# Halving the value products of a windowed attention on GpSimd before the output projection

**Profiler page.** One profiled execution on the slowest core, in us unless ns is written; L12 is line 12 of the kernel. 1 busy time (PEld: TensorE's weight loads), 2 busy tenths in 40 slices (PEclk: granted clock), 3 DMA queues, 4 the chain that ended last, 5 costly groups with the idle time before them and its releaser, 6 DMA issues.

```text
span 948.1 us, 20540 instructions
## 1 busy us (share of the span) xinstructions
PE 845.4 (89%) x7905; PEld 547.3 (58%) x7905; DVE 751.6 (79%) x1078; ACT 258.5 (27%) x469; POOL 242.1 (26%) x298
## 2 busy tenths in 40 slices
PE   5779999999999999999999896999999469999996
PEld 1455666566566556646556663777777355555552
DVE  5688888888988888888888756488884268888873
ACT  1121212112112121211212111445444224544451
POOL 2011011111111111111110124355662234444421
PEclk9799999999999999999999997999999869999999
DMA  6021011101101110110100033455553333323210
GB/s 234 1 67 68 14 55 66 55 11 66 66 0 66 66 45 21 66 33 0 33 22 1 12 129 95 155 162 160 169 160 133 119 91 88 109 89 100 89 44 34
DMA packets 32079, 71.04 MB, mean 75 GB/s; under 512 B 6128, under 2 KB 6256, under 8 KB 31792
## 3 DMA queue, kind: packets, MB, share of 16 engines
q1 hardware_dynamic: 25424, 49.88, 15.0%
q0 software_dynamic: 6320, 20.71, 7.7%
q10 hardware_dynamic: 304, 0.01, 0.0%
HBM read 49.88 MB, written 20.71 MB: 74 GB/s over the span
## 4 chain that ended last, share of the span: by engine, by line
PE 62%; DVE 23%; issue 6%; POOL 4%; ACT 2%; DMA 1%; DVEq 1%; POOLq 0%; ACTq 0%
PE ps L1148 57%; PE ps L1152 5%; DVE w_exp L786 4%; DVE w_exp L756 4%; DVE stats L717 3%; DVE X L1052 2%; POOL rstd L413 2%; POOL veps L410 2%; DVE X L796 1%; DVE X L792 1%; DVE work L734 1%; ACT w_exp L689 1%; DVE w_exp L1103 1%; DVE w_exp L1113 1%; DVE w_exp L1109 1%
## 5 line engine op out<-in xcount | busy, mean ns | idle before, releaser
L1148 PE MATMUL ps<-w_exp,work 128*32 128x256 f32 (+1 forms) x1494 | 204.5, 408 | 9.0 <-DVE w_exp L756 8.2
L786 DVE TENSOR_TENSOR w_exp<-ps,work 128x1024 f32<-128x1024 f32 x128 | 152.9, 1218 | 31.7 <-PE ps L1148 31.6
L1148 PE MATMUL ps<-w_exp,w_att 64*64 64x256 f32 (+1 forms) x2080 | 144.2, 391 | 11.4 <-ACT w_exp L689 11.4
L756 DVE TENSOR_TENSOR w_exp<-work 128x1024 f32<-128x1024 f32 (+1 forms) x96 | 146.5, 1569 | 5.2 <-ACT work L549 5.2
L1148 PEld LDWEIGHTS ps<-w_exp,work 128*32 128x32 f32 (+1 forms) x1494 | 112.9, 136 | 61.0 <-DVE w_exp L756 34.8
L1148 PEld LDWEIGHTS ps<-work,w_shared 128*128 128x128 f32 x1024 | 118.9, 195 | 12.7 <-issue 12.7
L1148 PE MATMUL ps<-work,w_shared 128*128 128x128 f32 x1024 | 125.1, 281 | 0.0
L1148 PE MATMUL ps<-work 32*128 32x256 f32 (+1 forms) x1152 | 91.8, 392 | 28.3 <-DVE w_exp L786 24.0
L410 POOL TENSOR_SCALAR veps<-mv 128x1 f32<-128x1 f32 x64 | 26.1, 407 | 353.0 <-DVE mv L722 353.0
L1148 PEld LDWEIGHTS ps<-w_exp,w_att 64*64 64x64 f32 (+1 forms) x2080 | 78.0, 135 | 59.1 <-issue 21.9
L1148 PEld LDWEIGHTS ps<-work 32*128 32x128 f32 (+1 forms) x1152 | 63.8, 188 | 72.1 <-issue 67.8
(11 more groups left out here) (147 smaller groups left out, 994.4 us busy)
## 6 DMA issues: line engine op xcount, KB each, us to landing
y_slots<-work SPq DMA_DIRECT2D x47, 256.0 KB, 2.3
ctx_t<-in_ctx SPq DMA_DIRECT2D x32, 256.0 KB, 2.6
w_exp<-in_w_gu SPq DMA_DIRECT2D x16, 512.0 KB, 3.7
X<-in_x SPq DMA_DIRECT2D x16, 256.0 KB, 4.0
w_exp<-in_w_dn SPq DMA_DIRECT2D x16, 256.0 KB, 4.2
x_rows<-work SPq DMA_DIRECT2D x16, 256.0 KB, 2.0
out<-w_exp SPq DMA_DIRECT2D x16, 256.0 KB, 2.0
w_shared<-in_w_sgu SPq DMA_DIRECT2D x1, 2048.0 KB, 9.1
```

Of the source, the lines that this page charges most:

```text
L756: dve.tensor_tensor(zr[slot][:, at * T:(at + nw) * T].rearrange("p (w t) -> p w t", w=nw), q.unsqueeze(1).broadcast_to([P, nw, T]), window ...
L786: dve.tensor_tensor(half_slot(n).rearrange("p (w c t) -> p c w t", w=GW, c=4), ps[:, bank:bank + 2, :].rearrange("p b (h w t) -> p (b h) w ...
L1148: return pe.matmul(out, lhsT, rhs, start=start, stop=stop, **kw)
```

**Old kernel.**

- measured, median of 3: 949.95 us (949.25 to 952.53)
- profiled execution: 949.86 us, span 948.1 us
- PE busy: 845.4 us, 89%
- DVE busy: 751.6 us, 79%
- ACT busy: 258.5 us, 27%
- POOL busy: 242.1 us, 26%
- chain that ended last: PE 62%, DVE 23%, issue 6%, POOL 4%
- stretch 100 to 500 us (first layer): PE 376.81, DVE 353.85, ACT 74.14, POOL 57.64 us of 400

**Computes.**

```python
# layer 0: windowed cross attention over T=512, 8 heads of 8 channels, window 16
q = Wq @ layernorm(x) + bq;  k = Wk @ ctx + bk;  v = Wv @ ctx + bv   # per batch, 64 x 512
dots[h,t,w] = sum_d q[h,d,t] * k[h,d,t+w-8] * 8**-0.5
attn = softmax(dots, axis=w)
out[h,d,t] = sum_w attn[h,t,w] * v[h,d,t+w-8]
x = x + tanh(g_xattn[0]) * (Wo @ out + bo)
# then: 16 experts with top-2 router and a shared expert; layer 1: channel attention, dequantised linear
x = x + tanh(g_ffn[0]) * (moe(layernorm(x)) + shared(layernorm(x)))
x = x + tanh(g_xattn[1]) * attention1(layernorm(x), ctx)
x = x + tanh(g_ffn[1]) * (layernorm(x) @ dequant(qweight, lut4).T + bias)   # 4 bits where the row norm is at most 64, else 8
```

**Change tried.** After each of the first six `av` steps GpSimd adds the second half of the product (two windows, 128 x 512) to the first, in place. `out_step` of these six waits for that sum and multiplies two windows in place of four; the other two steps stay. On TensorE the steps stand in another order around the spread rounds. `add_ffn` and `count` on GpSimd come behind the adds. The router's small operations on VectorE, which stood between `av(0)` and `av(3)`, come before `av(0)`.

```diff
+PAIRED = 6
+            def add_pairs():
+                for n in range(PAIRED):
+                    z = half_slot(n)
+                    pool.wait_ge(s.av_read, n + 1)
+                    pool.tensor_tensor(z[:, 0:SLOT // 4], z[:, 0:SLOT // 4], z[:, SLOT // 4:SLOT // 2],
+                                       ALU.add).then_inc(s.pairs_added, 1)
...
                 if after:
                     root()
+                add_pairs()
                 if before2:
-                    pool.wait_ge(s.bc_done, ROUNDS * i + 1)
                     add_ffn(i - 2)
...
                     copy_logits(i - 1)
+                    top_logits(i - 1)
                 sum_exps(i)
...
                     up_in(i - 1)
+                    top_experts(i - 1)
+                    expert_numbers(i - 1)
+                    mark_experts(i - 1)
                 for n in range(STEPS):
                     av(i, n)
-                    if before and n < 4:
-                        (top_logits, top_experts, expert_numbers, mark_experts)[n](i - 1)
...
             def out_step(n):
                 par = n % 2
-                for w in range(GW):
+                if n < PAIRED:
+                    pe.wait_ge(s.pairs_added, n + 1)
+                    if n == PAIRED - 1:
+                        pe.sem_clear(s.pairs_added)
+                else:
+                    pe.wait_ge(s.av_read, n + 1)
+                    if n == STEPS - 1:
+                        pe.sem_clear(s.av_read)
+                last_w = GW // 2 if n < PAIRED else GW
+                for w in range(last_w):
...
-                for n in range(STEPS):
-                    pe.wait_ge(s.av_read, n + 1)
-                    if n == STEPS - 1:
-                        pe.sem_clear(s.av_read)
-                    if n % 2 == 0 and n // 2 + 1 < ROUNDS:
-                        spread_round(n // 2 + 1)
-                    out_step(n)
+                for m in range(1, ROUNDS):
+                    pe.wait_ge(s.av_read, 2 * m - 1)
+                    spread_round(m)
+                    for n in ((0,), (1, 2), (3, 4, 5, 6, 7))[m - 1]:
+                        out_step(n)
```

More of the change, by code:

```diff
@@ L227, in build @@
                 heads_done heads_turned spread_ready q_projected k_projected v_projected q_copied k_copied v_copied
-                qk_done d_done diff_read exp_done p_ready bc_done av_read w_done r_read xo2_ready x1_done
+                qk_done d_done diff_read exp_done p_ready bc_done av_read pairs_added w_done r_read xo2_ready x1_done
                 x1_ready a_link x2_stored x2_turned x2T_ready logits_done logits_read r_link routed gated g_done u_done
```

**Effect.** Faster: a run takes 1.4% less time than it did.

The kernel after takes 935.9 us (934.31 to 938.61, 4 runs) against 949.6 us before (947.93 to 952.53): a ratio of 0.9857, 95% interval 0.9837 to 0.9876.

What follows compares the result with a forecast made beforehand. The prediction took GpSimd's row of six adds to bound the turn, leaving the last output step near 215.8 us, where it ended before. Within 0.1 us a turn times 16 gave about +1 us: 951 us, range 943 to 958 us.

Steps and rivals of the forecast that it cites:

- The step that failed: GpSimd's six adds in the value part: a row ending about 8.3 us behind the first product's end, near 213.3 us.
- The pause it went by: Between GpSimd operations: a following one starts up to 0.18 us later; the forecast took 0.1 us between adds.
- The router's 0.2 us: VectorE before the value products: the router's operations last about 1 us in a 0.84 us wait, delaying the first product perhaps 0.2 us.
- the sum: Value part: first product's end at 205.0 us, adds until about 213.3, then 2.5 us; last output step ends near 215.8.
- the forecast of "no change": Whole kernel: ScalarE's gating and all behind it stay within 0.1 us a turn, about +1 us in 16 turns; chance 0.34.
- The last product was forecast to end sooner: VectorE's value products: the last two spread rounds follow the products at once, so the last product ends 0.6 us earlier.
- the chain from the last add over half a step and two whole ones: TensorE behind the adds: 0.14 + 0.47 + 1.87 = 2.5 us until the last output step ends.
- The rival about the experts' add: GpSimd's experts' add, behind the six, runs into the next turn's products: 0.5 us a turn, 958 us; slower had chance 0.34.

**Why the kernel got faster, and where the prediction went wrong.**

**The main cause.** TensorE's output steps after the value products are half as long for six of eight. In the kernel before, two spread rounds stood behind whole output steps and VectorE waited for them, 0.23 and 0.61 us a turn; now they come when VectorE needs them, its last product ends 0.95 us sooner (these waits, less a new one of 0.22 us, are 0.62 of it; the rest is, by my estimate, the router's operations that no longer stand between the products), and the last output step, on which the residual hangs through ScalarE's gating, ends 0.69 us sooner. A turn falls from 33.53 to 32.77 us. With the halved steps and no adds at all, which leaves half of six products out of the sum, the kernel took 933.4 us (ratio 0.9837); with whole steps, no adds, the same order and the same place of the router it took 951.5 us (ratio 1.0031). The two kernels differ in the halving alone, and it is worth 18 us. Whether it would be in the old order of the steps, no run shows.

**The step that failed.** The prediction put GpSimd's six adds into a row that ends 8.3 us behind the first product, with 0.2 us ahead of the first add and 0.1 us between two, and so let GpSimd eat the gain. In the trace the first add begins 0.07 us behind the first product, and the six take 7.57 us, 1.26 us each with hardly a gap; they end 7.64 us behind the first product's end (208.90 less 201.26). The mechanism was right, a row of adds on which TensorE waits, but the row was sized 0.66 us too long. The pause it went by, 0.18 us between two operations of GpSimd, belongs to a pair where the second waits for the first; these adds wait for products, and the second, fourth and sixth product had ended 0.2 us before their adds began.

**The router's 0.2 us.** The prediction let the router's operations, moved ahead of the products, delay the first product by 0.2 us. It starts 1.29 us behind the start of the first spread round, before 1.28: they just fit TensorE's spread round. With the first product thus about 0.2 us sooner than forecast and the row of adds 0.66 us shorter, the last add ends 10.16 us behind the first spread round and not 11.0, as the sum had it. These 0.8 us are also what the forecast of "no change" missed the turn by, and they come to 13 us in 16 turns, most of the 15 us between 951 and 935.9.

**What was right.** The last product was forecast to end sooner (by 0.6 us; it is 0.95), and the chain from the last add over half a step and two whole ones was forecast at 2.5 us (2.54, from 208.90 to 211.44). TensorE does wait for GpSimd now, 0.51 us before these steps, and without the adds the turn would be another 0.18 us shorter. The gain was only sized as if the adds were slower.

**What was not in the sum.** The prediction multiplied one steady turn by 16; the 0.76 us of a steady turn come to 12.2 us in this way. The first residual came 2.7 us earlier and the last period was 2.4 us shorter, both more than 0.76, and TensorE's clock has a part in both. In the first turn it ran at half clock in either kernel (granted clock 0.50 from 30 to 35 us; from 35 to 39 us still 0.50 before, but 0.82 after): two whole output steps took 3.69 us there, against 1.96 in a steady turn, so halving them was worth more. In the last period the kernel before had a fall of its own (0.88 from 520 to 534 us) and the kernel after had none; I estimate that some 1.6 of the 2.4 us (2.4 less 0.76) are that fall and not the change. On the other side, three turns of the profiled run lost 2.2, 2.2 and 0.95 us to TensorE's clock, which fell to 0.50 of full speed (1.2 of 2.4 GHz) inside the value products, in the first two for about 7 us; the kernel before shows no such turn in the steady part. Ahead of the first fall, at 135.4 us, TensorE had waited 1.50 us for VectorE, up to 133.66 us. Every steady turn of both kernels has this wait, and the two runs without adds kept the clock in all their steady turns, so what decides it stays open. In the two profiled runs all this adds up to 10.3 us at the last residual. The 4.7 us beyond that arise in stages that the change does not touch, and no run shows them to be its work; I count them as the chance of these two runs.

**The router's place is worth nothing alone and 20 us beside the adds.** With only the router moved, the kernel took 949.85 us, as before. With the adds and all else changed, but the router's operations left between the products, it took 956.1 us, and with only its two marks left there also 956.1 us. The mark, a 128 x 16 tensor_scalar from SBUF, stands until the running add ends (up to 1315 ns in place of 236), and the products and adds behind it wait too. The prediction saw this move as a cost; it is what makes the adds pay. The Trainium skill, "GPSIMD Engine Reference", section "Specifications", says that GpSimd's SBUF interfaces are shared with VectorE and contend with instructions in a 2-port mode or with two SBUF inputs. The trace agrees for the `qk` products, which have two SBUF inputs and stand still (2.28 us for 1.2 with a seventh product halved), and for the value products, one input of which lies in PSUM and which take 1218 ns with and without an add beside them. The marks have one tensor input and stand still too; whether they ran in a 2-port mode no run shows. Not every small operation of VectorE stands still: the router's load of 128 x 8 values, put inside an add, took 0.08 us as before.

**The rival about the experts' add.** The prediction's way to a slower kernel was that this add, now behind the six, runs into the next turn's products. With six pairs it nearly does: it ends at 210.13 us, and the first of these products, issued at 209.85, takes 1.35 us in place of 1.2. With a seventh pair it slips between the two products, the second takes 2.28 us, and the kernel took 953.4 us. The mechanism was real; six pairs end just early enough.

**What to carry to other kernels.**

The adds moved to GpSimd cost nothing beside VectorE products that read PSUM (1218 ns with and without them), but two VectorE marks of 0.23 us on SBUF alone, put between the products, cost 20 us in all. So look at what VectorE runs in the same stretch, find in the trace which of its operations stand still (the marks did, the router's small load did not) and move those out, and look at what GpSimd's queue does right behind. A row of GpSimd adds whose inputs are ready was sized by the add's own duration here (six in 7.57 us at 1.27 us each), without a pause for each. When an engine that holds up a chain is relieved, look for the waits that it caused earlier in the stage (here the spread rounds), not only for its own busy time.

**What the hardware showed that I had not expected.**

The exclusion between the two engines lasts for whole instructions and works in both directions: a VectorE mark of 0.23 us took up to 1.3 us beside an add of 1.27 us and ended 0.04 us behind it, and a GpSimd add of 1.28 us took 2.25 us behind a `qk` product; `count` on GpSimd, 0.22 us before, takes 1.21 us beside the `qk` products in the kernel after. TensorE's clock fell to half in three single turns of a loop whose turns are otherwise alike, and these lost 2.2, 2.2 and 0.95 us.
